# One GpSimd product split around a VectorE pass, causal zeros moved from TensorE to GpSimd, and one load cut in two

### What does this kernel compute?

```python
def _layer(x, ...):                     # two per stack: 4 in all
    q, k, v = split(shift_token(x) @ wqkv)          # 8 heads of 64
    q = l2norm(q) * qs;  k = l2norm(k) * ksc
    q, k = rotary_xpos(q, k)
    o = local_attention(q, k, v)        # windows of 128: own window and the one before
    x = x + o @ wo
    h = layernorm(shift_token(x))       # half of the features come from the token before
    a, g = split(h @ w1 + b1)
    return x + (a * gelu(g)) @ w2 + b2

x = x + 0.5 * stack(layernorm(x))
score = einsum('bhqd,bhkd->bhqk', q, k) / sqrt(16)  # 16 heads of 16, S = 4096
score = where(causal, score, -inf)
x = x + (softmax(score) @ v) @ wo + bo              # on layernorm(x)
x = x + 0.5 * stack(layernorm(x))
```

### What does the change do?

In local attention the one product of q and k with the norms becomes two: q at once, k after a wait for all eight scaled heads of the tile before; TensorE waits for each apart. In causal attention the mask products and their constants go; GpSimd sets the entries above the diagonal to zero in the exponentials instead, and TensorE waits for that before it sums the values of a diagonal duo. GpSimd's copy of the next pair's values and its split of the maxima are placed among those selects. In the MLP the load of shifted rows 0 to 126 becomes two loads, of 112 and 15 rows.

```diff
+SHIFTED_ROWS = [(0, 112), (112, P - 1)]
...
-    nc.sync.dma_start(h[1:P, :, P:D], X[0:P - 1, bass.ds(g * GT, GT), P:D]).then_inc(sem.mh_in, 16)
+    for rows in SHIFTED_ROWS:
+        nc.sync.dma_start(h[rows[0] + 1:rows[1] + 1, :, P:D], X[rows[0]:rows[1], bass.ds(g * GT, GT), P:D]).then_inc(sem.mh_in, 16)
...
-                    pe.wait_ge(sem.qk_rotated, cur.count + 1)
                     for c, slot in ((0, QT), (1, KT)):
+                        pe.wait_ge(sem.qk_rotated, 2 * cur.count + c + 1)
...
-                nc.gpsimd.tensor_tensor(qk[:].rearrange("p c (h d) -> p (c h) d", d=WD), qk[:].rearrange("p c (h d) -> p (c h) d", d=WD),
-                                        rnorm[:, cur.slot].unsqueeze(2).broadcast_to([P, 2 * WH, WD]), ALU.mult).then_inc(sem.qk_rotated, 1)
+                for c in range(2):
+                    if c == 1 and exists(pair, odd, -1):
+                        pass_gate(pool, sem, sem.probs_normal, WH * last.count + WH)
+                    nc.gpsimd.tensor_tensor(qk[:, c].rearrange("p (h d) -> p h d", d=WD), qk[:, c].rearrange("p (h d) -> p h d", d=WD),
+                                            rnorm[:, cur.slot, c * WH:(c + 1) * WH].unsqueeze(2).broadcast_to([P, WH, WD]), ALU.mult).then_inc(sem.qk_rotated, 1)
...
+DIAGONAL = [n for n, (g, j) in enumerate(UNITS) if j >= GT * g]
...
-                diagonal = j >= GT * g
                 for head in range(2):
                     mm = nc.tensor.matmul(st[:, n % 2, head, col:GW], k[rows(head, MROWS), b, j * P:(j + 1) * P],
-                                          q[rows(head, MROWS), b, g * GW + col:(g + 1) * GW], start=True, stop=not diagonal)
-                if diagonal:
-                    blocks = 2 if n == 1 else 1
-                    for head in range(2):
-                        mm = nc.tensor.matmul(st[:, n % 2, head, col:col + blocks * P], m.identb[:],
-                                              m.cmask[:, 2 - blocks:2].rearrange("p a i -> p (a i)"), start=False, stop=True)
+                                          q[rows(head, MROWS), b, g * GW + col:(g + 1) * GW], start=True, stop=True)
                 mm.then_inc(st_made, 1)
...
                     pe.wait_ge(exp_made, FREE_ST + NU * p + 2 * duo + 2)
+                    if j0 >= GT * g:
+                        pe.wait_ge(past_kept, NT * p + DIAGONAL.index(2 * duo) + 2)
...
+            def keep_past(p, n):
+
+                col = first_column(n)
+                width = 2 * P if n == 1 else P
+                probs_n = probs[:, n % PROBS, :, col:col + width]
+                pass_gate(pool, sem, exp_made, FREE_ST + NU * p + n + 1)
+                nc.gpsimd.affine_select(probs_n, probs_n, [[0, 2], [1, width]], ALU.is_ge, zero, base=P - width, channel_multiplier=-1).then_inc(past_kept, 1)
...
+                for duo in range(NDUO):
+                    for n in (2 * duo, 2 * duo + 1):
+                        if n in DIAGONAL:
+                            keep_past(p, n)
+                    if duo == 2 and more:
+                        next_values(p, b)
+                    for kind, g, ahead in ITEMS[duo]:
+                        if kind == "max" and (more or not ahead):
+                            split_maxima(p + 1 if ahead else p, g)
```

More of the change, by code:

```diff
@@ L88, in token_statistics @@
 def token_statistics(nc, m, sem, dve, count):
-    dve.wait_ge(sem.mh_in, 64 * count + 64)
+    dve.wait_ge(sem.mh_in, 16 * (3 + len(SHIFTED_ROWS)) * (count + 1))
     for t in range(GT):
@@ L1087, in ps @@
             return ctx.enter_context(nc.psum_tensor(name, shape, dt))
-        names = """past_set s_made s_read st_made exp_made pv_done o_read v_cleared v_in neg_made max_high_made split_made maxT_copied
+        names = """past_set past_kept s_made s_read st_made exp_made pv_done o_read v_cleared v_in neg_made max_high_made split_made maxT_copied
             max_row_in max_in""".split()
-        (past_set, s_made, s_read, st_made, exp_made, pv_done, o_read, v_cleared, v_in, neg_made, max_high_made, split_made, maxT_copied,
+        (past_set, past_kept, s_made, s_read, st_made, exp_made, pv_done, o_read, v_cleared, v_in, neg_made, max_high_made, split_made, maxT_copied,
          max_row_in, max_in) = (ctx.enter_context(nc.semaphore("d_" + n)) for n in names)
@@ L1328, in _ @@
         def _(pool):
+            zero = pool.to_reg(0.0)
             nc.gpsimd.memset(vh[:], 0.0).then_inc(v_cleared, 1)
@@ L1341, in split_maxima, with next_values @@
                 nc.gpsimd.tensor_tensor(max_parts[:, :, 1], neg_max[:], max_parts[:, :, 0].bitcast(F32), ALU.subtract).then_inc(split_made, 1)
+            def keep_past(p, n):
[4 more added lines that the diff above has]
+                nc.gpsimd.affine_select(probs_n, probs_n, [[0, 2], [1, width]], ALU.is_ge, zero, base=P - width, channel_multiplier=-1).then_inc(past_kept, 1)
+            def next_values(p, b):
+                pass_gate(pool, sem, pv_done, FREE_PROBS + NU * p)
+                for head in range(2):
+                    nc.gpsimd.tensor_copy(vh[:, 1 - b, head, :, 0:HD + 1], m.V[:, :, bass.ds(2 * p + 2 + head, 1)].rearrange("p t o d -> p (t o) d")).then_inc(v_in, 1)
             for kind, g, _ in FIRST_ITEMS:
@@ L1561, in build @@
         m.ident = sb("ident", [P, P])
-        m.identb = sb("identb", [P, P], BF16)
-        m.cmask = sb("cmask", [P, 3, P], BF16)
         m.masks = sb("masks", [P, 3, 2 * P])
@@ L1614, in _ @@
                 nc.sync.dma_start(m.masks[:], a["masks"]).then_inc(sem.consts_in, 16)
-                nc.sync.dma_start(m.identb[:], a["identb"]).then_inc(sem.consts_in, 16)
-                nc.sync.dma_start(m.cmask[:], a["cmask"]).then_inc(sem.consts_in, 16)
-                sp.wait_ge(sem.consts_in, 64)
+                sp.wait_ge(sem.consts_in, 32)
             @block.gpsimd
@@ L1672, in causal_tables @@
     return np.ascontiguousarray(tables.reshape(NT, P, 2, 2, HD).astype(np.float32))
[L1675 to L1679, removed]
 def arrays(i):
@@ L1705, in arrays @@
         "cbias": np.concatenate([f("attn_bq"), f("attn_bk"), f("attn_bv")]), "cwo": np.ascontiguousarray(f("attn_wo").T), "cbo": f("attn_bo"),
-        "crope": causal_tables(), "cmask": causal_masks(), "identb": np.eye(P, dtype=mybir.dt.np(BF16)),
+        "crope": causal_tables(),
         "rope": window_tables(), "masks": window_masks(), "ident": np.eye(P, dtype=np.float32),
```

### Where does the old version spend its time?

How to read it: one execution, slowest core, us unless ns; L and a number is a source line. 1 busy time by engine, 2 the same in 40 slices (tenths; PEclk the granted TensorE clock), 3 DMA queues, 4 the chain that set the end, 5 groups by cost and what they waited for, 6 DMA issues and landing times. The chain is left out here.

```text
span 4773.5 us, 101318 instructions
## 1 busy us (share of the span) xinstructions
PE 4244.7 (89%) x32768; PEld 2819.3 (59%) x32768; DVE 3767.3 (79%) x9036; ACT 2697.8 (57%) x5204; POOL 1334.7 (28%) x1271
## 2 busy tenths in 40 slices
PE   5999899997987499989989999998699989899897
PEld 4887787886864133333333333333588868688776
DVE  6999558997668698969887898994699956799855
ACT  5666336665333176757666676766366633566632
POOL 5665006664025000000000000002566610566400
PEclk9999999999999599979898999999899999999998
DMA  3000101000016302020210202001200010100012
GB/s 98 20 20 16 37 16 43 20 20 32 22 56 177 53 4 29 2 29 2 28 18 13 29 2 29 2 2 32 77 20 20 20 33 18 42 19 20 16 38 79
DMA packets 178530, 149.48 MB, mean 31 GB/s; under 512 B 22321, under 2 KB 173457, under 8 KB 176529
## 3 DMA queue, kind: packets, MB, share of 16 engines
q1 hardware_dynamic: 136144, 120.78, 10.7%
q10 hardware_dynamic: 42112, 25.17, 1.7%
HBM read 82.45 MB, written 29.88 MB: 24 GB/s over the span
## 5 line engine op out<-in xcount | busy, mean ns | idle before, releaser
L1258 ACT ACTIVATE d_probs<-d_st 128x1024 f32<-128x1024 f32 (+3 forms) x1152 | 1089.3, 956 | 546.5 <-PE d_st L1189 287.0
L1296 DVE TENSOR_REDUCE d_chunk_max<-d_s 128x1 f32<-128x512 f32 x1792 | 1150.2, 686 | 145.2 <-PE d_s L1158 107.9
L1213 PE MATMUL d_o<-d_probs,d_v 128*32 128x256 f32 (+1 forms) x8704 | 717.7, 396 | 8.6 <-issue 3.6
L1158 PE MATMUL d_s<-d_k,d_q 48*128 48x512 f32 (+3 forms) x2304 | 584.2, 503 | 157.8 <-DVE d_chunk_max L1296 81.6
L1158 PEld LDWEIGHTS d_s<-d_k,d_q 48*128 48x128 f32 x2304 | 225.7, 192 | 658.8 <-DVE d_chunk_max L1296 471.5
L363 ACT ACTIVATE probs_s<-scores_s,lowest_s 128x256 f32<-128x256 f32 x1024 | 508.1, 498 | 142.7 <-DVE lowest_s L412 142.7
L430 DVE TENSOR_SCALAR probs_s<-probs_s,rsum_s 128x256 f32<-128x256 f32 x1024 | 505.9, 556 | 9.0
L412 DVE CUSTOM_DVE_ANT_0 scores_s<-ring_s,masks 128x256 f32<-128x256 f32 x1024 | 363.1, 420 | 125.3 <-PE ring_s L295 125.3
L1189 PE MATMUL d_st<-d_q,d_k 50*128 50x512 f32 (+3 forms) x2304 | 459.9, 394 | 0.8 <-ACT d_probs L1258 0.4
L1339 POOL CAST d_max_parts<-d_neg_max 128x8 fp32r<-128x8 f32 x64 | 12.2, 191 | 1575.8 <-DVE d_neg_max L1301 1526.3
L488 POOL TENSOR_TENSOR rnorm_s<-ssq_s,minus_half 128x16 f32<-128x16 f32 x128 | 375.5, 2934 | 10.7
(11 more groups left out here) (155 smaller groups left out, 8638.2 us busy)
## 6 DMA issues: line engine op xcount, KB each, us to landing
rope_raw_s<-in_rope_dram SPq DMA_DIRECT2D x128, 128.0 KB, 3.4
parts_dram<-c_partsT ACTq DMA_DIRECT2D x32, 512.0 KB, 3.7
d_q<-parts_dram SPq DMA_DIRECT2D x42, 256.0 KB, 11.2
d_k<-parts_dram SPq DMA_DIRECT2D x42, 256.0 KB, 15.7
h_s<-tokens SPq DMA_DIRECT2D x128, 64.0 KB
mlp_h_s<-tokens SPq DMA_DIRECT2D x32, 256.0 KB
h_s<-tokens SPq DMA_DIRECT2D x128, 63.5 KB
mlp_h_s<-tokens SPq DMA_DIRECT2D x32, 254.0 KB
```

The costliest lines, as they stand in the source:

```text
L1158: nc.tensor.matmul(s_ps[:, (n + head) % BANKS, 0:w], q[rows(head, SROWS), b, t * P:(t + 1) * P], k[rows(head, SROWS), b, c * GW:c * GW + w ...
L1213: mm = nc.tensor.matmul(o_ps[32 * c:32 * c + 32, cols], vh[:, b, head, j0 + odd], probs[:, n % PROBS, head, cols], start=(j0 == 0 and half ...
L1258: nc.scalar.activation(probs[:, n % PROBS, :, col:GW], st[:, n % 2, :, col:GW], ACT.Exp).then_inc(exp_made, 1)
L1296: nc.vector.tensor_reduce(largest, s, AX.X, ALU.max).then_inc(s_read, 1)
```

### What were the times without the change?

| | us |
|---|---|
| median of 3 runs | 4782.17 |
| the profiled execution, its own time | 4775.79 |
| its span in the profile | 4773.5 |
| TensorE matmul busy | 4244.7 (89%) |
| VectorE busy | 3767.3 (79%) |
| ScalarE busy | 2697.8 (57%) |
| GpSimd busy | 1334.7 (28%) |
| causal attention, 1651 to 3300, mask products busy | 76.5 |
| mean granted TensorE clock | 0.951 |

### Did it help?

Faster: a run takes 3.5% less time than it did.

The changed kernel takes 4621.93 us (median of 4 runs, 4608.68 to 4637.66) against 4782.59 us before (4 runs). The ratio is 0.9653, 95% interval 0.9627 to 0.9679: 160.7 us less. The profiled execution has a span of 4623.9 us, 149.6 us less than the one before.

A forecast was written before the change was run, and what follows sets the result against it. TensorE was to limit the local attention tile once its wait for VectorE went. Local 75 to 100 us, causal 10 to 30, load 0: 85 to 130 us off 4782, likeliest 110, so 4672 us, range 4615 to 4735.

The forecast's parts named there:

- The bound of local attention: Local attention, loop of about 13.3 us a tile: TensorE, the busiest engine, waits for VectorE's sum, 0.75 us each, 118 waits.
- The reason: Local attention: VectorE's first four scalings take 2.93 us beside GpSimd's q and k product, the last four 1.14 us without it.
- The term for local attention: Local attention: 0.6 to 0.8 us a tile over 4 layers of 31 tiles, 75 to 100 us saved.
- the q half was said to stay beside the scaling: Local attention: q's product, about 0.95 us, still overlaps the scaling; VectorE gets back 0.9 to 1.8 us a tile.
- That k would be just ready for TensorE: Local attention: the k half ends about 1 us after the last scaling, so TensorE should find it just ready.
- The term that failed is the split load: MLP load of shifted rows: the queue goes sooner, but VectorE's statistics show no wait for it, so 0 us.
- Causal attention was put at 10 to 30 us: Causal attention, 256 diagonal units without their two mask products: only 10 to 30 us taken as saved.
- VectorE's row maxima pace the diagonal units: Causal attention: VectorE's ten back-to-back reductions take 6.58 us, 1.32 us a unit beside TensorE's 1.4, limiting the gain.
- the 50 to 70 us that the prediction began from: Causal attention: at most this saving from dropping mask products, some 0.2 us start to start in each of 256 diagonal units.
- the room that the timeline showed: Causal attention: 1.7 us between the second unit's exponential and its values product, for GpSimd zeros estimated below 1 us.
- The feared select of 3 us: Causal attention: a GpSimd select near 3 us delays TensorE in 128 diagonal duos, about 390 us, time near 5070 us.

### Why was the prediction right in direction and short by 50 us?

The main cause of the 160.7 us is that in local attention GpSimd's product of k with the norms was moved out of the way of VectorE's scaling of the probabilities. With that part alone the kernel took 4688.45 us, a ratio of 0.9773, and its profiled span fell by 87.8 us. The second cause is the load of 127 shifted rows cut into 112 and 15: alone it gave 4743.74 us, a ratio of 0.9894, and 42.0 us of span. The causal part alone gave a ratio of 0.9957, near 20 us. The three ratios multiplied give 0.963; 0.9653 was measured, and the difference is within their intervals. The prediction was 110 us, of which nothing for the load.

- The bound of local attention was named rightly: TensorE stopped in every tile for VectorE's sum of the tile before, 89.0 us over 118 waits, and 23.7 us over 8 waits are left. The tile loops, from the first to the last turning of the 32 tiles and summed over the four layers, fell from 1609.9 to 1528.7 us.
- The reason was right too: VectorE's first four scalings were slow because GpSimd worked beside them. With the product only split, and q and k back to back, the four took 2.84 us and the kernel 4777.34 us, a ratio of 0.9974; with k held until the scaling was done they took 1.14 us. The Trainium skill states in "SBUF — State Buffer", section "SBUF: two separate sides", that VectorE in a two-port mode and GpSimd share one pair of ports as an exclusive lock, held for the whole instruction. The trace agrees with a block and not with a shared rate: before, the first scaling took 1.65 us and ended 0.14 us after GpSimd's product of q and k, the second took 0.83 us beside GpSimd's next product, that of the rotation tables, and the last two took 0.34 us each. That second product was not in the prediction; it moves back together with k, and by the overlaps it is an estimated 0.3 us of the 1.8 us.
- The term for local attention was put at 75 to 100 us, and 87.8 us were measured in the traces, 101 us by the medians (86 to 132 us by the interval). That is in part luck. The term was counted from 0.75 us a wait, but this mean holds the 8 long waits at the ends of the layers, 23.7 us, which the change does not touch. The 110 waits that went were 65.3 us, 0.59 us each. The tile loops won more than that, 79.1 us with this part alone, because TensorE's busy time in them fell too, from 1518.0 to 1498.7 us, at the same granted clock of 0.98 to 0.99. That fits products that overlap once no wait stands between them, but no run tested it by itself.
- One detail was off: the q half was said to stay beside the scaling. In the tile that was read after the change it ends at 393.50 us and the scaling begins at 393.69 us, and over the run a scaling takes 353 ns where it took 556 ns, so VectorE got back the whole 1.8 us. As TensorE had waited for less than that, it changed little; VectorE now waits for scores 209.4 us where it waited 125.3 us. That k would be just ready for TensorE was right: 15 waits in 128 tiles, 13.4 us.
- The term that failed is the split load, put at 0. The argument was that VectorE's statistics showed no wait for it. The wait was elsewhere: SyncE stood 11.14 us at the issue of a one-row load behind the load of 127 rows, and all engines wait for SyncE at the end of the block of local attention. The profile of before had the row, TensorE's first MLP product with 9.18 us of idle time put down to its own queue, in four layers 37.1 us; it names no DMA. It fell to 3.8 us. After that idle time TensorE's granted clock was 0.74 over the next 10 us, its products at 0.63 us (the level of 1.2 GHz) against 0.39 us (2.4 GHz); without it the clock was 1.00. That is the 8.7 us by which the MLP itself got shorter with the load cut: in the first layer 2.38 us were won in its first 6 us and 2.39 us by its end.
- That it is the hold and not the landing was shown by issuing the 127 rows last: the stretch from the end of the tile loops to the MLP's first product was 31.5 us shorter all the same, in four layers. That the load itself is slow was shown too, by the 24.4 us that VectorE's statistics then waited for it. The Trainium skill, "DMA: Bandwidth & Descriptors", section "Why a DMA increments its semaphore by 16 and not by 1", says that a transfer from SyncE runs on the largest number of engines up to 16 that divides its outermost size, and names 127 partitions as a case of one engine. The trace agrees: as one load the rows went at 22 GB/s for some 11 us and took 6.7% of the time of 16 engines, and all loads of a group, cut in two, went at 222 to 295 GB/s for most of 2.7 us.
- Causal attention was put at 10 to 30 us, and near 20 us were measured (7 to 35 us by the interval). The reason given, that VectorE's row maxima pace the diagonal units, was only part of it. The 76.5 us of mask products lay in part over other products: without them TensorE was busy 42.1 us less at the same granted clock of 0.93, so the 50 to 70 us that the prediction began from were not there to win. The stage got 31.4 us shorter in that pair of traces, and the other 10.7 us became idle time, which is the part that VectorE's pace can have taken. GpSimd's selects had the room that the timeline showed: 0.415 us each, waited for 2.9 us in all, and leaving them out altogether gave the same ratio, 0.9959. The feared select of 3 us did not come.

### What carries over to other kernels?

When an elementwise GpSimd operation overlaps a scaling by VectorE from SBUF to SBUF, compare that scaling's duration with and without overlap, and hold the GpSimd work that is not urgent until the scaling is done. A load may show no waiter and still set the time, through the queue that issues it: look for long issue rows of SyncE, and for idle time at the end of a block that is put down to an engine's own queue. Here a load over 127 rows was worth cutting into a part that is a multiple of 16 and a rest. And count a wait that a change removes without the places that it leaves, such as the ends of loops; take what an operation costs an engine from the engine's busy time with and without it, and not from the operation's own.

### What was not expected of the hardware?

- An issue on SyncE's queue can take 11.14 us for a load of one row when a slow load stands ahead of it. Issued last, the same slow load itself took 0.75 us to issue.
- The 127-row load ran at 22 GB/s. With the rows cut into 112 and 15, they and the 256 KB of the unshifted half were through in some 2.7 us, mostly at over 220 GB/s.
- 9.18 us without work left TensorE at the level of 1.2 GHz over the first products of the MLP (0.63 us each), where 0.93 us of idle time left it at 2.4 GHz (0.39 us each).
- The same causal products on TensorE were busy 1537.7 us in one execution and 1574.6 us in another, at granted clocks of 0.93 and 0.90, and the stage was 38.5 us longer; that is more than the whole causal part of the change.
- A VectorE scaling of 0.35 us that started beside a GpSimd product took 1.65 us and ended 0.14 us after the product did.
